# The last 512 edges of a message-passing stage in four parts, and two weight splits on VectorE

### What is the reference?

```python
def mish(x):
    return x * jnp.tanh(jax.nn.softplus(x))
src, dst = (edge_index[0], edge_index[1])
edge_feat = jnp.concatenate([x[src], x[dst], edge_attr], axis=-1)
h = mish(edge_feat @ W1 + b1)
messages = mish(h @ W2 + b2)
agg = jax.ops.segment_sum(messages, dst, num_segments=x.shape[0])
u = mish(jnp.concatenate([x, agg], axis=-1) @ W3 + b3)
out = u @ W4 + b4
y = x + out
```

### Which lines change?

The last step (s = NS - 1) is handled tile by tile: four parts of 128 edges (128x512), each with its own semaphores, its own slices of `t1` (scratch), of `h_hi`/`h_lo` (message parts) and of the new `pre_last` (with bias), so that nothing of it shares a buffer with step NS - 2. ScalarE squares parts 0 and 1, VectorE parts 2 and 3. The bias of the second half of step NS - 2, and the one-hot matrix and first bias of the last step, are made earlier in VectorE's order. The low parts of W3's lower half and of W4 move from GpSimd to VectorE, and their high parts move later in ScalarE's order, W3's behind all messages and W4's behind the transposed sums. The products, their number and their precision stay the same.

```diff
--- before.py
+++ after.py
@@ -98,6 +98,7 @@
...
+        pre_last = sb("pre_last", [P, TPS, D], F32)
...
@@ -274,6 +271,12 @@
...
+        ending = {k: sem("last_" + k) for k in ("psum", "pre", "exp", "cap", "square", "square_dve", "ln", "r", "y", "hi", "lo")}
+        m_last_hi = lambda j: h_hi[:, 0, j, :]
+        m_last_lo = lambda j: h_lo[:, 0, j, :]
+        t_last = lambda j: t1[:, j // 2, j % 2, :]
+        last_ps = lambda j: l1_ps[j // 2][:, j % 2, :]
...
@@ -456,10 +459,6 @@
...
-            pool.wait_ge(wu_hi_ready, 1)
-            pool.tensor_tensor(w3b_lo[:, :, :], w3_sb[:, DC:2 * DC, :], w3b_hi[:, :, :].bitcast(F32), ALU.subtract).then_inc(wu_lo_ready, 1)
-            pool.wait_ge(wu_hi_ready, 2)
-            pool.tensor_tensor(w4_lo[:, :, :], w4_sb[:, :, :], w4_hi[:, :, :].bitcast(F32), ALU.subtract).then_inc(wu_lo_ready, 1)
...
@@ -624,29 +623,60 @@
             step(NS - 3, 1)
             step(NS - 2, 0, "no layer 1 after")
+            def exp_last(j):
+                if j == 0:
+                    act.wait_ge(l1["lo"], 2 * NS)
+                act.wait_ge(ending["pre"], j + 1)
+                act.activation(t_last(j), pre_last[:, j, :], ACT.Exp).then_inc(ending["exp"], 1)
+            def square_last(j):
+                act.wait_ge(ending["cap"], j + 1)
+                act.activation(t_last(j), t_last(j), ACT.Square, bias=1.0).then_inc(ending["square"], 1)
+            def quotient_last(j, squared, count, bias):
+                act.wait_ge(squared, count)
+                act.activation(t_last(j), t_last(j), ACT.Ln, bias=bias).then_inc(ending["ln"], 1)
+                act.wait_ge(ending["ln"], j + 1)
+                act.activation(t_last(j), t_last(j), ACT.Exp, scale=-1.0).then_inc(ending["r"], 1)
+            def high_last(j):
+                act.wait_ge(ending["y"], j + 1)
+                if j == 0:
+                    act.wait_ge(l2["psum"], 2 * NS - 2)
+                act.activation(m_last_hi(j), t_last(j), ACT.Copy).then_inc(ending["hi"], 1)
+            exp_last(0)
+            high2(NS - 2, 1)
+            exp_last(1)
+            square_last(0)
+            quotient_last(0, ending["square"], 1, 1.0)
+            exp_last(2)
+            high_last(0)
+            square_last(1)
+            quotient_last(1, ending["square"], 2, 1.0)
+            exp_last(3)
+            high_last(1)
+            quotient_last(2, ending["square_dve"], 1, 2.0)
+            high_last(2)
+            quotient_last(3, ending["square_dve"], 2, 2.0)
+            high_last(3)
             act.wait_ge(l1["psum"], 2 * NS)
             act.wait_ge(ld_w3, 16)
             act.activation(w3b_hi[:, :, :], w3_sb[:, DC:2 * DC, :], ACT.Copy).then_inc(wu_hi_ready, 1)
-            high2(NS - 2, 1)
-            for half in range(2):
-                exp2(NS - 1, half)
-            for half in range(2):
-                quotient(l2, t2, 2 * NS - 2 + half, half, final=True)
-            for half in range(2):
-                high2(NS - 1, half)
+            act.wait_ge(agg_done, NS)
+            for c in range(NC):
+                act.activation(agg[:, c, :], pg[:, c, :], ACT.Copy, scale=-2.0).then_inc(agg_ready, 1)
+            for c in range(NC):
+                act.wait_ge(aggT_ps, c + 1)
+                act.activation(aggT_hi[:, :, c * P:(c + 1) * P], pb[:, c, :].rearrange("p (k n) -> p k n", n=P), ACT.Copy).then_inc(aggT_hi_ready, 1)
             act.wait_ge(ld_w4, 16)
             act.activation(w4_hi[:, :, :], w4_sb[:, :, :], ACT.Copy).then_inc(wu_hi_ready, 1)
-            act.wait_ge(agg_done, NS)
-            for c in range(NC):
-                act.activation(agg[:, c, :], pg[:, c, :], ACT.Copy, scale=-2.0).then_inc(agg_ready, 1)
-            for c in range(NC):
-                act.wait_ge(aggT_ps, c + 1)
-                act.activation(aggT_hi[:, :, c * P:(c + 1) * P], pb[:, c, :].rearrange("p (k n) -> p k n", n=P), ACT.Copy).then_inc(aggT_hi_ready, 1)
...
@@ -924,8 +950,28 @@
             step(NS - 3, 1)
             step(NS - 2, 0, more=False)
-            layer2(NS - 1, 1, 0, final=True)
-            layer2(NS - 1, 1, 1, final=True)
+            def layer2_last(j):
+                at = slice(j * P, (j + 1) * P)
+                n = 0
+                for k in range(DC):
+                    for a, b in ((h_hi, w2_hi), (h_hi, w2_lo), (h_lo, w2_hi)):
+                        done = pe.matmul(last_ps(j), a[:, 1, k, at], b[:, k, :], start=n == 0, stop=n == 3 * DC - 1)
+                        n += 1
+                done.then_inc(ending["psum"], 1)
+            def sum_last(j):
+                pe.wait_ge(ending["lo"], j + 1)
+                for n in range(NC):
+                    for low, part in enumerate((m_last_hi(j), m_last_lo(j))):
+                        done = pe.matmul(pg[:, n, :], ohd[:, 1, j, n * P:(n + 1) * P], part,
+                                         start=False, stop=j == TPS - 1 and low == 1)
+                if j == TPS - 1:
+                    done.then_inc(agg_done, 1)
+            pe.wait_ge(l1["lo"], 2 * NS)
+            pe.wait_ge(l1["y"], 2 * NS)
+            for j in range(TPS):
+                layer2_last(j)
             uT_ps = pc.rearrange("p b (k n) -> p (b k) n", n=N)
@@ -946,9 +992,11 @@
             update_of_z(3)
             pe.wait_ge(ld_b3, 16)
-            pe.wait_ge(l2["pre"], 2 * NS)
+            pe.wait_ge(ending["pre"], TPS)
             transposed(pa[:, 0, 0:DC], b3_nat[:, :], DC).then_inc(b3T_ps, 1)
-            sum_messages(NS - 1, 1, final=True)
+            pe.wait_ge(ohd_ready, NS)
+            for j in range(TPS):
+                sum_last(j)
             for n in range(NC):
                 pe.wait_ge(agg_ready, n + 1)
...
@@ -1280,15 +1328,37 @@
...
+            def bias_last(j):
+                dve.wait_ge(ending["psum"], j + 1)
+                dve.tensor_tensor(pre_last[:, j, :], last_ps(j), b2_rows[:, :], ALU.add).then_inc(ending["pre"], 1)
+            def cap_last(j):
+                dve.wait_ge(ending["exp"], j + 1)
+                dve.tensor_scalar(t_last(j), t_last(j), EXP_CAP, None, ALU.min).then_inc(ending["cap"], 1)
+            def square_last(j):
+                dve.wait_ge(ending["cap"], j + 1)
+                dve.scalar_tensor_tensor(out=t_last(j), in0=t_last(j), scalar=2.0, in1=t_last(j),
+                                         op0=ALU.add, op1=ALU.mult).then_inc(ending["square_dve"], 1)
+            def finish_last(j):
+                dve.wait_ge(ending["r"], j + 1)
+                dve.scalar_tensor_tensor(out=t_last(j), in0=t_last(j), scalar=0.5, in1=pre_last[:, j, :],
+                                         op0=ALU.subtract, op1=ALU.mult).then_inc(ending["y"], 1)
+            def low_last(j):
+                dve.wait_ge(ending["hi"], j + 1)
+                dve.tensor_tensor(m_last_lo(j), t_last(j), m_last_hi(j).bitcast(F32), ALU.subtract).then_inc(ending["lo"], 1)
             def step(s, parity, at=None):
@@ -1308,13 +1378,19 @@
                 low1(s + 1, 1 - parity, 1)
                 if at in ("first", "second"):
                     with_bias(s, 1, first)
+                final = at == "no layer 1 after"
+                if final:
+                    with_bias(s, 1)
                 finish2(s, 0)
-                if at not in ("first", "second"):
+                if at not in ("first", "second", "no layer 1 after"):
                     with_bias(s, 1)
                 cap2(s, 1)
                 low2(s, 0)
-                if at != "no layer 1 after":
+                if not final:
                     cap1(s + 2, 0)
+                else:
+                    dst_onehots(NS - 1, 1)
+                    bias_last(0)
                 finish2(s, 1)
             dve.wait_ge(ld_b2, 16)
@@ -1335,16 +1411,24 @@
             step(NS - 3, 1)
             step(NS - 2, 0, "no layer 1 after")
-            with_bias(NS - 1, 0, final=True)
+            bias_last(1)
+            cap_last(0)
             low2(NS - 2, 1)
-            with_bias(NS - 1, 1, final=True)
-            cap2(NS - 1, 0, final=True)
-            cap2(NS - 1, 1, final=True)
-            dst_onehots(NS - 1, 1)
-            finish2(NS - 1, 0)
-            finish2(NS - 1, 1)
-            low2(NS - 1, 0)
-            low2(NS - 1, 1)
+            cap_last(1)
+            bias_last(2)
+            finish_last(0)
+            cap_last(2)
+            low_last(0)
+            square_last(2)
+            bias_last(3)
+            finish_last(1)
+            cap_last(3)
+            low_last(1)
+            square_last(3)
+            finish_last(2)
+            low_last(2)
+            finish_last(3)
+            low_last(3)
             def fw1_low(f, parity):
@@ -1362,10 +1446,15 @@
             for c in range(NC):
                 dve.tensor_tensor(y4[:, c, :], z[:, c, :], b4_rows[:, :], ALU.add).then_inc(residual, 1)
+            dve.wait_ge(wu_hi_ready, 1)
```

(49 more changed lines are left out.)

### What did one profiled run look like?

One profiled execution on the slowest core, in us unless ns is written; L12 is line 12 of the kernel. 1 busy time (PEld: TensorE's weight loads), 2 busy tenths in 40 slices (PEclk: granted clock), 3 DMA queues, 4 the chain that ended last, 5 costly groups with the idle time before them and its releaser, 6 DMA issues.

```text
span 590.6 us, 7069 instructions
## 1 busy us (share of the span) xinstructions
PE 516.7 (87%) x2545; PEld 421.2 (71%) x2545; DVE 452.4 (77%) x687; ACT 370.4 (63%) x382; POOL 199.3 (34%) x157
## 2 busy tenths in 40 slices
PE   4775697789999999999999999999996769999995
PEld 2543586677887787778778778778784557888884
DVE  7987726299878978888887887897885587677575
ACT  1624426298887987987888798798755622543340
POOL 2317537633534733753653563400033010000001
PEclk9988598797999999999999999999998869999998
DMA  8911045622323422422422432303201944665300
GB/s 245 268 26 36 1 140 181 178 61 82 103 75 108 124 71 89 142 71 72 141 82 82 120 106 71 108 0 125 107 1 57 324 121 149 194 212 176 110 32 37
DMA packets 38509, 65.40 MB, mean 111 GB/s; under 512 B 11156, under 2 KB 19608, under 8 KB 38488
## 3 DMA queue, kind: packets, MB, share of 16 engines
q1 hardware_dynamic: 28888, 33.66, 18.3%
q0 software_dynamic: 9600, 31.46, 17.9%
HBM read 63.54 MB, written 1.57 MB: 110 GB/s over the span
## 4 chain that ended last, share of the span: by engine, by line
PE 33%; DVE 25%; ACT 24%; issue 13%; POOL 2%; DMA 2%; DVEq 0%; ACTq 0%; SPq 0%
PE pg L1031 7%; DVE pre L1290 6%; ACT t L575 5%; ACT t L577 5%; PE pc L876 4%; ACT t L573 4%; PE pb L1007 4%; ACT h_hi L584 4%; PE pa L1007 4%; DVE t L1259 3%; DVE m_lo L1281 3%; ACT m_hi L591 2%; ACT t L553 2%; PE pg L888 2%; POOL edge_rows L442 2%
## 5 line engine op out<-in xcount | busy, mean ns | idle before, releaser
L442 POOL DMA_INDIRECT edge_rows<-xs_rows,idx_rows x60 | 78.9, 1314 | 134.3 <-PE pa L854 107.5
L876 PE MATMUL pc<-w_hi,h_hi 128*128 128x512 f32 x232 | 93.4, 403 | 3.0 <-DVE pre L1290 3.0
L876 PE MATMUL pc<-w_lo,h_hi 128*128 128x512 f32 x232 | 91.6, 395 | 0.0
L876 PE MATMUL pc<-w_hi,h_lo 128*128 128x512 f32 x232 | 91.6, 395 | 0.0
L442 POOL DMA_INDIRECT edge_rows<-xd_rows,idx_rows x60 | 75.3, 1256 | 19.4 <-issue 18.0
L575 ACT ACTIVATE t<-t 128x1024 f32<-128x1024 f32 x64 | 67.5, 1055 | 5.6 <-DVE t L1253 4.6
L553 ACT ACTIVATE t<-pre 128x1024 f32<-128x1024 f32 x32 | 33.9, 1060 | 59.1 <-DVE pre L1290 59.1
L577 ACT ACTIVATE t<-t 128x1024 f32<-128x1024 f32 x64 | 67.9, 1061 | 2.0
L888 PE MATMUL pg<-m_hi,ohd 128*128 128x512 f32 x128 | 52.5, 410 | 17.2 <-DVE m_lo L1281 17.2
L1249 DVE TENSOR_SCALAR t<-t 128x1024 f32<-128x1024 f32 x64 | 44.4, 693 | 21.4 <-ACT t L553 20.8
L1259 DVE SCALAR_TENSOR_TENSOR t<-t,pre 128x1024 f32<-128x1024 f32 x32 | 39.2, 1225 | 27.4 <-ACT t L577 27.4
(11 more groups left out here) (295 smaller groups left out, 1171.5 us busy)
## 6 DMA issues: line engine op xcount, KB each, us to landing
fw_raw<-in_L_ffn_W_dram SPq DMA_DIRECT2D x16, 1024.0 KB, 7.3
w_sb<-in_L_gnn_W_dram SPq DMA_DIRECT2D x2, 2048.0 KB, 10.5
ea_raw<-in_edge_attr_dram SPq DMA_DIRECT2D x4, 512.0 KB, 7.7
fb_rows<-in_L_ffn_b_dram SPq DMA_DIRECT2D x8, 256.0 KB, 6.1
w_sb<-in_L_gnn_weight_dram SPq DMA_DIRECT2D x1, 1024.0 KB, 9.0
w_raw<-in_L_gnn_W_dram SPq DMA_DIRECT2D x1, 1024.0 KB, 7.8
w_sb<-in_L_gnn_W_dram SPq DMA_DIRECT2D x1, 1024.0 KB, 11.4
edge_rows<-xs_rows,idx_rows POOLq DMA_INDIRECT x60, 3.8
```

What stands on the lines that cost most here:

```text
L442: pool.indirect_dma_start(edge_rows[:, s % 2, which, t, :], None, (xs_rows, xd_rows)[which][:, :], bass.IndirectOffsetOnAxis(idx_rows[:, w ...
L876: last = pe.matmul(dest[:, j, :], a[:, parity, k, at], b[:, k, :], start=n == 0, stop=n == 3 * DC - 1)
```

### What were the times without the change?

| | before |
|---|---|
| median of three runs | 591.65 us (591.41 to 592.51) |
| the profiled execution's own time | 592.59 us |
| its span | 590.6 us |
| TensorE (PE) busy | 516.7 us, 87% |
| VectorE (DVE) busy | 452.4 us, 77% |
| ScalarE (ACT) busy | 370.4 us, 63% |
| GpSimd (POOL) busy | 199.3 us, 34% |

### What was predicted before the run?

The prediction took the last step's messages, not TensorE, to bound the end of message passing. Removing 3.25 us of idle and 1.7 us of slow matmuls, 5.0 us together, gave 591.65 - 5.0 = 586.6 us, range 584.8 to 588.4.

### What happened to the run time?

The kernel now needs 0.62% less time.

The changed kernel takes 588.04 us (median of four runs, 587.44 to 589.99) against 591.6 us before (591.41 to 592.51): a ratio of 0.9938, interval 0.9915 to 0.9961, 3.6 us less.

A forecast was written before the change was run, and what follows sets the result against it.

The forecast's parts named there:

- go from the products of z straight into the last sums: End of message passing: TensorE starts the sums at 443.7 us without 3.25 us idle, ending at 447.5 instead of 452.5.
- the last low part would be ready at about 444.7 us: Messages of the last step: the last of four low parts comes at about 444.7 us, the first three earlier.
- let GpSimd's subtraction go and the four parts shorten the chain: Last step's messages: GpSimd's subtraction taken away and parts of 128x512 made; 5.0 us together, no separate sizes.
- W4's low part on VectorE adds 0 to 0.4 us: At u: W4's low part ends on VectorE about when u's first products do, adding 0 to 0.4 us.
- everything behind the sums moves up by the same 5 us: Behind the last sums: copy, transposes and everything after, including the expert weights' loads, come 5 us earlier.
- the way to the other side: Behind TensorE's 3.5 us pause: slow matmuls cost up to 6.6 us, ending near 593.2 us; slower by over 0.2%: chance 0.03.
- its 1.7 us: Last sums: 16 matmuls took 5.5 us against 3.8 a step earlier; regaining that pace saves 1.7 us.

### Why was the prediction right, and which term was off?

**The main cause.** Before the change, a GpSimd subtraction (the low part of W3, 4.55 us) ran beside VectorE just when the messages of the last 512 edges needed VectorE. A VectorE subtraction that takes 1.23 us elsewhere took 4.74 us, and everything behind it came 3.5 us late (another 0.40 us came from ScalarE's copy of W3 ahead of it, which moved in the same edits). The distances below are taken from the first product of z (the nodes' own part) in each trace. With only the two weight splits moved away and the last step still in halves, the subtraction is back at 1.23 us and TensorE starts the last sums exactly where it does with the whole change, 10.78 us behind that product instead of 14.10, and the last output operation comes 3.58 us earlier, against 3.52 us with the whole change. Its median fell by only 2.6 us against 3.6; in its trace 1.1 us more pass behind that operation, in the wait for the stores of the output, and why stays open. With the four parts alone and GpSimd left where it was, the transposes come 3.15 us earlier instead of 4.92 and the last output operation 1.69 us: the parts are another way to most of the same gain. With the parts and both low parts made by GpSimd, but W3's some 14 us later, the last output operation comes 3.40 us earlier, so the time of the subtraction matters and hardly its engine.

The Trainium skill, in "SBUF — State Buffer", section "SBUF: two separate sides", states that VectorE and GpSimd share a port pair under an exclusive lock: where a VectorE instruction runs in a 2-port mode, or has two SBUF inputs while GpSimd's reads SBUF, whichever starts first keeps the pair for its whole length and the other blocks. The traces agree: the 4.74 us instruction, with two SBUF inputs, ended 1.08 us behind the end of GpSimd's, and with parts alone a cap of 0.41 us, with one SBUF input and in a mode that no trace shows, took 4.39 us and ended 0.29 us behind it. In the kernel before, GpSimd's subtraction of W4 began while VectorE's additions from SBUF were under way, overlapped them by 0.65 us and took 5.07 us instead of 4.53 to 4.58.

**Point by point.** The forecast was 586.6 us in a range of 584.8 to 588.4; 588.04 us was measured, 1.4 us above the forecast. That it lies inside the range is in part luck: 5.0 us were forecast, 3.6 gained, and the range ends at a gain of 3.25; measured again beside the kernel before, the same kernel had a median of 588.95 us, 2.6 us below it. Of executions at the same mean clock (0.945) the change's took 3.6 us less there.

- That TensorE would go from the products of z straight into the last sums, without the 3.25 us of idling and at full clock, held: the last sums start 3.32 us earlier and take 4.61 us up to the transposes instead of 6.21. Together 4.92 us were won, where 5.0 were forecast.
- That the last low part would be ready at about 444.7 us of the old timeline held, 0.6 us on the safe side: it was ready at 445.08 us in a trace in which the products of z start 0.98 us later, so at 444.1.
- The prediction let GpSimd's subtraction go and the four parts shorten the chain, and did not say what each is worth. Up to the last output operation the parts bring nothing once the subtraction is gone: with halves the last low part is ready 11.26 us behind the first product of z, with parts 11.21, while TensorE is at the last sums from 10.78 on and its own work is the limit.
- That W4's low part on VectorE adds 0 to 0.4 us held at its lower end: from the first W3 product to VectorE's work on u it is 3.22 us before, and 3.22 us with halves and moved splits, where W4's low part ends 0.08 us before that work begins. In the change it ends 1.43 us before.
- The step that failed is that everything behind the sums moves up by the same 5 us. VectorE's work on u moved up by 3.57 us and the last output operation by 3.52. The first 3.3 us of the W3 products ran at a granted clock of 0.53, the 1.2 GHz level, behind a stretch of 3.45 us in which TensorE does only the transposes while it waits for copy and split; 24 of them took 4.48 us instead of 3.12. The prediction named this as the way to the other side, at the right place but at up to 6.6 us, if all the matmuls that follow slowed down; one stretch of 3.3 us did, for 1.35 us, and in a second trace of the same kernel again (4.49 us). That pause does not bring the slow stretch by itself: it was 3.44 us before the change, with the W3 products at full clock behind it.
- The slow clock is not new. Before, it lay on the last sums, behind the idling of 3.25 us (0.54 over 3.5 us), and the forecast booked its 1.7 us as a gain. From the first sum to the transposes 1.60 us were won, but the W3 products became slower by 1.36 us, so only some 0.25 us of it stayed.

**Whether the slow stretch can be had back.** With five extra matmuls (128x256, their product unread) in the change's pause of TensorE the W3 products ran at full clock and VectorE began on u 1.36 us earlier than in the change, but the W4 products and the first expert layer took 0.76 and 0.26 us longer, and 0.33 us remained at the last output operation. With ten of them the W3 products ran at full clock too and no later matmuls that were compared became longer, but the W3 products started 1.39 us later, and the last output operation came 0.15 us later than in the change. With the halves and moved splits the W3 products ran at full clock behind the same pause, unfilled, and the first expert layer took 7.89 us instead of 6.47; with the four parts alone it was so too (7.92 us). The Trainium skill, in "TensorE: Matmul & The Clock Gate", section "HAM oscillation — how this bites in real kernels", states that idle gaps throttle the engine and that the work behind them starts cold. The trace before agrees at the last sums, and the two filled pauses agree at the W3 products; but in the trace before, in that with halves and in that with the four parts alone the W3 products ran at full clock behind the unfilled pause. So what decides on which matmuls the slow stretch falls stays open.

### What carries over to other kernels?

Look in the timeline for one instruction of a group that takes several times its group's mean, and for what GpSimd does at that time; making the weight splits behind the messages was worth as much here, up to the last output operation, as doing so and rebuilding the last step in four parts as well. Once the waiting engine's own work is the limit, cutting the chain that it waited for finer brought nothing more. The gain from matmuls at full clock again came to some 0.25 of 1.60 us here, since the slow stretch fell on the next ones: ask where it goes before booking it whole.

### What did the runs show of the hardware that was not expected?

- One GpSimd subtraction held up a VectorE instruction with a single SBUF input as well: a cap of 128x512 took 4.39 us instead of 0.41. Work that read PSUM was not held: 0.88 us beside a GpSimd subtraction for the first operation on u. The other way round, GpSimd's subtraction of W4 took 5.07 us instead of 4.53 to 4.58 where VectorE's additions from SBUF were under way when it began.
- A slow stretch of the TensorE clock that left the W3 products came back at later matmuls in two cases and not in a third: 1.36 us became 1.02 us (0.76 + 0.26) with five extra matmuls in the pause and 1.42 us (7.89 - 6.47) at the first expert layer with halves, but nothing with ten extra matmuls, where the W4 products took 7.34 us and the first expert layer 6.46, as in the change.
- Extra matmuls in a pause are not free: ten products held the next useful ones up by 0.44 and 0.95 us, five of them by nothing that the trace shows (transposes at 15.39 us and W3 products at 18.15 us, as in the change).
